# Adding the input by accumulating transfers, and moving the low parts from GpSimd to VectorE, in a window-attention and wavelet block

## Chip, core and metric

The kernel runs on one core of a Trainium2 chip. The metric is the device time of one execution in microseconds (us). The reader needs five engines: TensorE (PE) multiplies matrices, VectorE (DVE) and ScalarE (ACT) work element by element, GpSimd (POOL) does so more slowly and can issue transfers, and SyncE (SP) only issues transfers (DMAs).

## What is computed

The input x is 8 images of 32 channels, 128 x 128, in float32. The reference, cut to its steps:

```
g  = (x - mean_c) / sqrt(var_c + 1e-5)                    # per image and channel
ll, lh, hl, hh = haar(g)                                  # four bands of 64 x 64
filt = relu(conv1x1(relu(conv3x3([lh, hl], w_high1)), w_high2))
v    = dwconv3x3(conv1x1(ll, w_qkv))[v part];  v = v * filt + v
q    = normalised 8x8 windows of roll(ll, -4), 4 heads of 8
out  = softmax((q q^T + bias) * temperature) applied to the windows of v
out  = conv1x1(roll(out, 4), w_proj)
lh2, hl2, hh2 = relu(conv3x3([lh, hl, hh], w_highout))
y    = x + inverse_haar(out, lh2, hl2, hh2)
```

## The kernel before

An image lies in the 128 partitions as 4 quarters of 32 channels, so each partition holds 32 rows of 128 values (4,096 floats) of x. `x_all` has three such places, used in turn. The work goes image by image, eight times. Each engine has its own program, in which `step_image(img, nxt, prev)` writes out by hand the order of its work in one image: `img` is the image whose convolutions and attention run, `nxt` is being prepared, `prev` is being finished. Semaphores join the programs, and each engine works strictly in the order written.

Preparation: VectorE takes the statistics of x (`channel_stats`, 8 instructions and two short ones), TensorE averages them over the quarters (`mean_tile`, for the mean and then for the variance), ScalarE makes the scale from them, and VectorE makes the wavelet sums in four chunks (`dwt`, four instructions a chunk) into `sums`. ScalarE writes the normalised bands as float16 (the high part) into `staged` (`norm_low_low`, `norm_bands`), then scales the bands in `sums` (`scale_bands`). GpSimd subtracts the high part from the scaled band and writes the remainder, also as float16, as the low part (`low_parts`, four instructions a chunk). Transfers then copy `staged` to `stack`, where the convolutions can read all rows with their neighbours: 15 by SyncE (`next_fills`) and 5 by GpSimd (`fill_low`). TensorE multiplies high and low parts with high and low parts of the weights.

TensorE's order in an image: `square_sums`, a wait for the 20 fills, convolution pairs for v and hh, `project` of the image before, pairs for the hidden layer with the mean and the variance of the next image among them, the second halves, then `high`, `filt`, transposes and eight units of attention (`score`, `weigh`). ScalarE evicts results, applies the exponentials (`exp_unit`) and masks the queries (`mask_queries`). VectorE normalises four groups (`normalise_group`).

The residual is added in place: `merge_high` adds the three upper bands to x in `x_all` in four parts between the normalisations, and `merge_low` adds the projection in the next image. SyncE then stores x from there, spread over the image (`store_spread`), and loads the image after next (`load`), also spread, both ahead of `next_fills` in its queue.

Of the kernel before, what the change touches and what calls it, by code (L numbers as in the profile page):

```python
# [33 lines left out]
P = 128  # L34
# [3 lines left out]
NQ = P // C  # L38
# [11 lines left out]
NX = 3  # L50
# [17 lines left out]
BANK_OF = {"ss_0": 0, "ss_1": 1, "v_0": 2, "hh_0": 3, "proj_0": 6, "proj_1": 7, "mean": 6, "h1_0": 4, "h1_1": 5,  # L68
           "var": 7, "v_1": 0, "hh_1": 1, "filt_0": 6, "h1_2": 4, "h1_3": 5, "lh_0": 2, "hl_0": 3, "filt_1": 7, "lh_1": 0,
# [6 lines left out]
TILE_LISTS = {PROLOGUE: list(OF_NEXT), EPILOGUE: list(OF_LAST), 0: [t for t in TILES if t not in OF_LAST],  # L76
# [38 lines left out]
def build(nc, x, temperature, table, w_high1, w_high2, w_highout, w_qkv, w_dw, w_proj, out):  # L115
# [3 lines left out]
    with ExitStack() as ctx:  # L119
# [6 lines left out]
        def sem(name):  # L126
# [3 lines left out]
        x_all = sb("x_all", [P, NX, XQ])  # L130
# [16 lines left out]
        gate = sb("gate", [P, QPIX])  # L147
        v_in = sb("v_in", [P, QPIX])
# [3 lines left out]
        att = sb("att", [P, QPIX])  # L152
        projected = sb("projected", [P, QPIX])
# [28 lines left out]
        w_part = x_all[0:C, 1:NX, :].rearrange("p a b -> p (a b)")[:, 0:CONVS * TAPS * P].rearrange(  # L182
            "p (s t g d c) -> p s t g d c", s=2, t=CONVS // 2 * TAPS, g=2, d=2, c=C)
# [47 lines left out]
        stored = [sem(f"stored{p}") for p in range(NX)]  # L231
# [13 lines left out]
        scaled = sem("scaled")  # L245
# [43 lines left out]
        def uses_until(holder, b):  # L289

            per_image = len([t for t in TILES if BANK_OF[t] == b])
            of_next, of_last = (len([t for t in of if BANK_OF[t] == b]) for of in (OF_NEXT, OF_LAST))
            assert of_next == of_last
            if holder == PROLOGUE:
                return 0
            if holder == EPILOGUE:
                return per_image * B - of_next
            if isinstance(holder.i, int) and holder.i == 0:
                return of_next
            return per_image * holder.i  # L300
# [13 lines left out]
        x_sb = [x_all[:, p, :] for p in range(NX)]  # L314
        x_view = [t.rearrange("p (r a c e) -> p r a c e", a=2, c=HW, e=2) for t in x_sb]
# [33 lines left out]

        block = ctx.enter_context(nc.Block())  # L350

        @block.gpsimd
        def _(pool):
# [8 lines left out]
            def low_parts(img, chunks=range(CH)):  # L362

                for c in chunks:
                    pool.wait_ge(scaled, CH * img.i + (c + 1))
                    rows = slice(CR * c, CR * c + CR)
                    high, low = staged_rows[:, 0, :, rows, 2:PITCH], staged_rows[:, 1, :, rows, 2:PITCH]
                    _, low_high, pair = bands_of(c)
                    for band, whole in ((BAND_LL, low_low_rows[:, rows, :]), (BAND_LH, low_high),
                                        (BAND_HL, pair[:, 0]), (BAND_HH, pair[:, 1])):  # L370
                        last = pool.tensor_tensor(low[:, band], whole, high[:, band], ALU.subtract)  # L371
                    last.then_inc(lowed, 1)
# [51 lines left out]
            low_parts(FIRST)  # L424
# [8 lines left out]
            over_images(step_image)  # L433

        @block.sync
        def _(sp):
            def pieces(q):

                r0 = 2 * (q * QR + SHIFT)
                return [(at, (r0 * W + at) % (H * W)) for at in range(0, XQ, RUN)]  # L440

# [13 lines left out]
            def store(img, q):  # L455

                for at, of in pieces(q):
                    sp.dma_start(out_rows[bass.ds(C * img.i, C), of:of + RUN],
                                 x_sb[img.place][C * q:C * q + C, at:at + RUN]).then_inc(stored[img.place], 16)
# [21 lines left out]

            sp.wait_ge(dve_cleared, 3)
# [6 lines left out]

            def store_spread(img, during):  # L490

                sp.wait_ge(merged, img.i + 1)
                for q in range(NQ):
                    if during is not None and q > 0:
                        wait_tile(sp, during, ("h1_3", "hl_0", "filt_1")[q - 1])
                    store(img, q)
# [10 lines left out]
            def step_image(img, nxt, prev):  # L507
                if prev is not None:
                    store_spread(prev, img)
                after = IMAGES[img.i + 2] if img.i + 2 < B else None  # L510
                if after is not None:
                    need(sp, stored[after.place], 16 * X_DMAS * after.trip)
                    for q in range(NQ):
# [6 lines left out]
            for q in range(NQ):  # L520
                load(IMAGES[1], q)
# [3 lines left out]
            store_spread(LAST, None)  # L525
            for p in range(NX):
                sp.wait_ge(stored[p], 16 * X_DMAS * ((B - 1 - p) // NX + 1))

        @block.scalar
        def _(act):  # L530
# [18 lines left out]
            def scale_bands(img, c):  # L549

                act.wait_ge(normed, CH * img.i + (c + 1))
                nc.scalar.activation(sums[:, c, 1], sums[:, c, 1], ACT.Copy, scale=scale[:, :])
                _, _, pair = bands_of(c)
                nc.scalar.activation(pair[:, 0], pair[:, 0], ACT.Copy, scale=scale[:, :]).then_inc(scaled, 1)  # L554

# [688 lines left out]
```

## Time and profile before

| What | Value |
|---|---|
| time, median of 3 runs | 551.79 us (549.04 to 556.09) |
| the profiled execution, its time | 550.96 us |
| its span, first to last instruction | 549.2 us |
| granted clock of TensorE, mean | 0.957 of full speed |
| TensorE busy | 451.2 us, 82% |
| VectorE busy | 435.3 us, 79% |
| ScalarE busy | 325.4 us, 59% |
| GpSimd busy | 147.7 us, 27% |
| transfers | 52.89 MB, mean 96 GB/s |

A share of busy time is a mean over the whole span. Which engine holds the others up is read from the waits in the order of time.

### The profile page before, as it was taken

The numbers are of one execution on the slowest core, as the hardware profiler recorded it, in microseconds if no ns is written. First come the engines' busy times: TensorE is split into PE (matmuls) and PEld (weight loads), VectorE is DVE, ScalarE is ACT, GpSimd is POOL, SyncE is SP. The second block draws the span as 40 slices with busy tenths as digits, with TensorE's granted clock in tenths as the row PEclk, the third lists the DMA queues.
The fourth block names the chain that finished last, engine by engine and source line by source line (L and its number), as shares of the span: only waits on it lengthen the run. The fifth ranks groups of instructions, "written<-read, shape, count | busy, mean of one in ns | idle before, by whom it ended". The sixth has DMA issues, their size and how long they took to land.

```text
span 549.2 us, 26192 instructions
## 1 busy us (share of the span) xinstructions
PE 451.2 (82%) x12018; PEld 253.7 (46%) x12018; DVE 435.3 (79%) x564; ACT 325.4 (59%) x494; POOL 147.7 (27%) x214
## 2 busy tenths in 40 slices
PE   0106749998999799989998999899997999899950
PEld 0105225553655355545654555445653565355520
DVE  3899175898889969896989798979899798634871
ACT  0473218953897269845994489438972698345520
POOL 7276003340245005410524052402440054100000
PEclk9999979998999899989999999989998999999975
DMA  7004910270177207740586047802872072307006
GB/s 170 6 0 104 214 37 5 79 194 8 40 190 181 67 5 170 181 121 4 134 190 151 4 99 186 189 3 52 202 171 53 5 156 66 97 4 156 4 1 153
DMA packets 25789, 52.89 MB, mean 96 GB/s; under 512 B 8432, under 2 KB 11856, under 8 KB 25680
## 3 DMA queue, kind: packets, MB, share of 16 engines
q1 hardware_dynamic: 23552, 46.71, 36.3%
q0 software_dynamic: 1792, 4.33, 3.2%
q8 instruction: 94, 1.54, 1.2%
q10 hardware_dynamic: 336, 0.19, 0.1%
q14 instruction: 15, 0.12, 0.1%
HBM read 17.08 MB, written 16.78 MB: 62 GB/s over the span
## 4 chain that ended last, share of the span: by engine, by line
PE 45%; SPq 18%; ACT 15%; DVE 9%; DMA 6%; issue 4%; DVEq 0%; ACTq 0%
PE scores L1075 25%; SPq L346 15%; PE bank L1075 8%; ACT quer L649 5%; DMA stack<-staged 4%; ACT probs L630 3%; PE scores L1103 3%; PE group L1165 3%; PE group L1136 3%; DMA x_all<-in_x 2%; SPq L452 2%; ACT values L641 1%; ACT highs L624 1%; DVE inv_sum L974 1%; SPq L446 1%
## 5 line engine op out<-in xcount | busy, mean ns | idle before, releaser
L1075 PE MATMUL scores<-stack,w_conv 64*32 64x512 f16 x4608 | 147.2, 409 | 20.3 <-DMA stack<-staged 20.1
L1075 PEld LDWEIGHTS scores<-stack,w_conv 64*32 64x32 f16 x4608 | 70.8, 98 | 101.5 <-issue 51.2
L371 POOL TENSOR_TENSOR staged<-low_low,staged 128x256 f16<-128x256 f32 x32 | 28.0, 875 | 316.6 <-ACT sums L554 316.6
L630 ACT ACTIVATE probs<-scores,t_unit 128x1024 f32<-128x1024 f32 x64 | 71.1, 1110 | 36.3 <-PE scores L1103 35.9
L371 POOL TENSOR_TENSOR staged<-sums,staged 128x256 f16<-128x256 f32 x96 | 81.4, 873 | 0.0
L1103 PE MATMUL scores<-quer,q_unit 32*64 32x256 f32 x1024 | 69.9, 387 | 1.8 <-ACT quer L649 1.8
L1075 PE MATMUL bank<-stack,w_conv 64*32 64x512 f16 (+1 forms) x2736 | 68.8, 346 | 0.7 <-issue 0.7
L974 DVE RECIPROCAL inv_sum<-group 128x256 f32<-128x256 f32 x32 | 56.1, 1754 | 15.4 <-PE group L1124 15.4
L1075 PEld LDWEIGHTS bank<-stack,w_conv 64*32 64x32 f16 x2736 | 58.4, 92 | 13.7 <-issue 9.2
L748 DVE BATCH_NORM_STATS2 bn<-x_all 128x6 f32<-128x512 f32 x64 | 39.0, 679 | 20.6 <-DMA x_all<-in_x 20.6
L1103 PEld LDWEIGHTS scores<-quer,q_unit 32*64 32x64 f32 x1024 | 32.6, 131 | 37.5 <-issue 23.8
L624 ACT ACTIVATE h<-scores,w_scale 128x512 f32<-128x512 f32 x32 | 20.2, 684 | 41.5 <-PE scores L1075 41.5
L1118 PE MATMUL group<-probs,values 128*32 128x64 f32 x2048 | 41.9, 222 | 3.5 <-ACT probs L630 3.5
L1118 PEld LDWEIGHTS group<-probs,values 128*32 128x32 f32 x2048 | 31.5, 109 | 27.7 <-issue 16.5
L1124 PE MATMUL group<-probs,z_ones 128*32 128x128 f32 x1024 | 40.1, 273 | 0.4 <-issue 0.4
L944 DVE TENSOR_TENSOR x_all<-x_all,projected 128x2048 f32<-128x2048 f32 x16 | 35.9, 2285 | 4.0 <-ACT projected L659 4.0
L931 DVE TENSOR_TENSOR x_all<-x_all,highs 128x1024 f32<-128x1024 f32 x32 | 38.9, 1262 | 0.0
L1095 PE MATMUL scores<-bias_parts,flip_h 128*128 128x512 f16 x128 | 38.6, 384 | 0.0
L585 ACT ACT_TABLE_LOAD x8 | 10.3, 1283 | 43.3 <-DVE q_temp L806 43.3
L924 DVE TENSOR_TENSOR x_all<-x_all,highs 128x2048 f32<-128x2048 f32 x16 | 35.9, 2283 | 0.0
L649 ACT ACTIVATE quer<-q_unit,t_mask 128x1024 f32<-128x1024 f32 x32 | 34.2, 1153 | 0.0
L658 ACT ACTIVATE projected<-group 128x480 f32<-128x480 f32 x16 | 9.1, 572 | 36.7 <-PE group L1136 36.0
(127 smaller groups left out, 635.5 us busy)
## 6 DMA issues: line engine op xcount, KB each, us to landing
x_all<-in_x SPq DMA_DIRECT2D x128, 128.0 KB, 3.5
out<-x_all SPq DMA_DIRECT2D x128, 128.0 KB, 2.7
stack<-staged SPq DMA_DIRECT2D x72, 132.0 KB
stack<-staged POOLq DMA_DIRECT2D x24, 132.0 KB
stack<-staged SPq DMA_DIRECT2D x24, 99.0 KB
stack<-staged SPq DMA_DIRECT2D x24, 33.0 KB
stack<-staged POOLq DMA_DIRECT2D x8, 99.0 KB
stack<-staged POOLq DMA_DIRECT2D x8, 33.0 KB
```

The source lines that it names most:

```text
L346: eng.dma_start(stack[at:at + C, :, y * PITCH:(y + n) * PITCH], staged[C * q:C * q + C, part, 2 * half:2 * half + 2, r * PITCH:(r + n) * P ...
L371: last = pool.tensor_tensor(low[:, band], whole, high[:, band], ALU.subtract)
L630: nc.scalar.activation(probs[:, u % 2], scores[u % 2][:, :, :, :], ACT.Exp, scale=t_unit[:, :]).then_inc(exped, 1)
L649: last = nc.scalar.activation(quer[:, h, :], q_unit[:, :], ACT.Copy, scale=t_mask[:, h:h + 1])
L748: last = nc.vector.bn_stats(bn[:, j, :], x_at[:, 512 * j:512 * j + 512])
L931: last = nc.vector.tensor_tensor(dst, dst, px((lh, hh)[a]), op)
L974: nc.vector.reciprocal(inv_sum[:, :].rearrange("p (w n) -> p w n", n=N), group[b][:, 1, :, :]).then_inc(att_step, 1)
L1075: last = nc.tensor.matmul(bank[BANK_OF[name]][C * t:C * t + C, at:at + HW * rows], w_conv[2 * C * half:2 * C * half + 2 * C, split, pair, ...
L1095: nc.tensor.matmul(scores[b][:, 2 * s:2 * s + 2].rearrange("p w h n -> p w (h n)"), flip_h[:, :], bias_parts[:, :].unsqueeze(1).broadcast_ ...
L1103: last = nc.tensor.matmul(scores[b][N * y:N * y + N, 2 * s + j], keys_win[at:at + C, first + j, y], quer_win[at:at + C, :, first + j, y], ...
L1118: nc.tensor.matmul(group[g % 2][32 * h:32 * h + 32, 0, 2 * e + j, :], values[:, first + j, 2 * pair + s, h, :], probs[:, b, 2 * s + j, h, ...
L1124: last = nc.tensor.matmul(group[g % 2][32 * h:32 * h + 32, 1, 2 * e:2 * e + 2], z_ones[:, s, :], probs[:, b, 2 * s:2 * s + 2, h, :], start ...
```

## The change

x has two places instead of three, and its third one becomes `residual`. The residual y - x is no longer added to x in place. VectorE crosses the bands in four instructions (`cross_bands`, `cross_left`, `cross_low`) and writes the four positions of the result into `residual` (`merge`). GpSimd then issues 16 transfers that read x again from the chip's memory and add it to `residual` on the way (`add_input`), and SyncE stores from there when these have landed. Only the last image is still added in place; its final addition and its stores are cut in two halves, and ScalarE's queue issues half of the stores.

The low parts are made by VectorE, which takes the band before scaling, multiplies and subtracts in one instruction; ScalarE's `scale_bands` is gone. GpSimd has no work on elements left in the loop, but for one tiny instruction before its fills.

The order changes on every engine. The statistics and two of the four wavelet chunks of the image after next go to the end of VectorE's step, between the normalisations. TensorE makes the mean at the head of the image and the variance in the middle of the first pair. ScalarE masks the queries earlier, and does chunk 2 of the preparation before the first exponential. SyncE loads first, then fills, then stores. At the start, the second image is loaded before the first fills.

The core of the diff:

```diff
-NX = 3
+NX = 2
...
-        x_all = sb("x_all", [P, NX, XQ])
+        x_all = sb("x_all", [P, NX + 1, XQ])
...
+        residual = x_all[:, NX, :]
+        residual_view = residual.rearrange("p (r a c e) -> p r a c e", a=2, c=HW, e=2)
...
+            def add_input(img, parts):
+                pool.wait_ge(merged, img.i + 1)
+                for q in parts:
+                    for at, of in pieces(q):
+                        pool.dma_start(residual[C * q:C * q + C, at:at + RUN],
+                                       x_rows[bass.ds(C * img.i, C), of:of + RUN], accum_op=ALU.add
+                                       ).then_inc(added, 16)
...
             def step_image(img, nxt, prev):
+                if prev is not None:
+                    add_input(prev, range(NQ))
                 if nxt is not None:
-                    low_parts(nxt)
                     fill_low(nxt, img)
...
             def step_image(img, nxt, prev):
-                if prev is not None:
-                    store_spread(prev, img)
                 after = IMAGES[img.i + 2] if img.i + 2 < B else None
                 if after is not None:
-                    need(sp, stored[after.place], 16 * X_DMAS * after.trip)
-                    for q in range(NQ):
-                        if q > 0:
-                            sp.wait_ge(scored, UNITS * img.i + (0, 1, 2, 4)[q])
+                    sp.wait_ge(stats, img.i + 1)
+                    sp.wait_ge(split, CH * (img.i + 1))
+                    for q, mark in enumerate(("ss_1", "hh_0", "h1_1", "hh_1")):
+                        wait_tile(sp, img, mark)
                         load(after, q)
                 if nxt is not None:
                     next_fills(nxt, img)
+                if prev is not None:
+                    sp.wait_ge(added, 16 * X_DMAS * (prev.i + 1))
+                    for q in range(NQ):
+                        store(prev, q)
...
+            def low_parts(img, c):
+                dve.wait_ge(normed, CH * img.i + (c + 1))
+                rows = slice(CR * c, CR * c + CR)
+                high, low = staged_rows[:, 0, :, rows, 2:PITCH], staged_rows[:, 1, :, rows, 2:PITCH]
+                _, low_high, pair = bands_of(c)
+                nc.vector.tensor_tensor(low[:, BAND_LL], low_low_rows[:, rows, :], high[:, BAND_LL], ALU.subtract)
+                for band, whole in ((BAND_LH, low_high), (BAND_HL, pair[:, 0]), (BAND_HH, pair[:, 1])):
+                    last = nc.vector.scalar_tensor_tensor(out=low[:, band], in0=whole, scalar=scale[:, :],
+                                                          in1=high[:, band], op0=ALU.mult, op1=ALU.subtract)
+                last.then_inc(lowed, 1)
...
+            def merge(img):
+                need(dve, stored, 16 * X_DMAS * img.i)
+                dve.wait_ge(merge_step, 4 * img.i + 4)
+                for a, (mid, side) in enumerate(((sum_at, highs[:, 0, :]), (projected, left))):
+                    for e, op in ((0, ALU.add), (1, ALU.subtract)):
+                        last = nc.vector.tensor_tensor(residual_view[:, :, a, :, e], px(mid), px(side), op)
+                last.then_inc(merged, 1)
```

VectorE's order in one image after the change, for an image in the middle: mean of the next image, floor of the norms, `cross_left` of the image before, variance, shift, queries, half a band, wavelet chunk 2 of the next image, `cross_low` of the image before, low parts 0, wavelet chunk 3, first gate, half a band, `merge` of the image before, low parts 1, second gate, two half bands, value placement, low parts 2, `cross_bands`, half of the statistics of the image after next, normalisation 0, low parts 3, the other half of the statistics, normalisation 1, wavelet chunk 0, normalisation 2, wavelet chunk 1, normalisation 3.

## Rows read from the trace of the kernel before

**Rows 1.** The page, part 1: busy us, share of the span, instructions.

```profile
PE 451.2 (82%) x12018; PEld 253.7 (46%) x12018; DVE 435.3 (79%) x564; ACT 325.4 (59%) x494; POOL 147.7 (27%) x214
```

**Rows 2.** Stages, convolution start to convolution start: length, busy us of engines, clock, DMA.

```profile
59.87:125.87 66.00, 55.43 (x1478) 30.48 (x1479) 44.97 (x62) 36.47 (x56) 15.08 (x22) 0.95 0.41 95
125.87:184.09 58.22, 54.58 (x1494) 30.68 (x1495) 51.95 (x66) 39.81 (x61) 16.72 (x22) 0.97 0.47 113
...
416.97:474.25 57.28, 54.69 (x1494) 30.79 (x1495) 50.08 (x63) 39.48 (x61) 17.25 (x22) 0.97 0.34 78
474.25:549.20 74.95, 53.85 (x1502) 29.32 (x1502) 36.67 (x35) 27.68 (x38) 0.00 (x0) 0.87 0.26 59
```

**Rows 3.** Timeline at the end of a stage: start, length, engine, operation, idle before.

```profile
226.87 0.71 ACT L547 ACTIVATE staged<-sums,scale 128x512 f16<-128x512 f32 x1
...
227.84 12.66 SPq L346 DMA_DIRECT2D stack<-staged  x15
...
233.50 2.67 POOL L346 DMA_DIRECT2D stack<-staged  x5
...
238.36 1.98 PE L1030 MATMUL bank<-h,h_ones 128*128 128x512 f32 x4
...
240.79 0.42 DVE L979 TENSOR_TENSOR att<-group,inv_sum 128x256 f32<-128x256 f32 x1
...
242.38 4.93 PE L1075 MATMUL scores<-stack,w_conv 64*32 64x512 f16 x112 [2.03 <-DMA stack<-staged]
```

**Rows 4.** Timeline of the same stage, from its convolution start to the attention.

```profile
184.07 4.83 DVE L748 BATCH_NORM_STATS2 bn<-x_all 128x6 f32<-128x512 f32 x8
184.09 5.81 PE L1075 MATMUL scores<-stack,w_conv 64*32 64x512 f16 x144 [2.79 <-DMA stack<-staged]
...
214.87 1.09 PE L1196 MATMUL group<-ident,gate 128*128 128x128 f32 x8
...
216.33 1.40 DVE L781 TENSOR_SCALAR highs<-bank,w_scale 128x512 f32<-128x512 f32 x2
...
216.82 1.09 PE L1103 MATMUL scores<-quer,q_unit 32*64 32x256 f32 x16 [0.43 <-ACT quer L649]
...
219.00 0.50 ACT L546 ACTIVATE staged<-sums,scale 128x256 f16<-128x256 f32 x1
...
221.17 1.09 ACT L630 ACTIVATE probs<-scores,t_unit 128x1024 f32<-128x1024 f32 x1
...
223.47 1.76 DVE L974 RECIPROCAL inv_sum<-group 128x256 f32<-128x256 f32 x1 [1.79 <-PE group L1124]
```

**Rows 5.** Groups of VectorE's instructions in that stage: busy us, mean ns of one.

```profile
L931 DVE TENSOR_TENSOR x_all<-x_all,highs 128x1024 f32<-128x1024 f32 x4 | 4.9, 1254 | 0.0
...
L924 DVE TENSOR_TENSOR x_all<-x_all,highs 128x2048 f32<-128x2048 f32 x2 | 4.5, 2282 | 0.0
...
L795 DVE TENSOR_TENSOR sums<-sums 128x512 f32<-128x512 f32 x4 | 2.8, 692 | 0.1
...
L917 DVE TENSOR_TENSOR highs<-highs 128x1024 f32<-128x1024 f32 x1 | 1.2, 1225 | 0.0
```

**Rows 6.** Groups of instructions over the whole span: GpSimd's subtractions, one short VectorE instruction.

```profile
L371 POOL TENSOR_TENSOR staged<-sums,staged 128x256 f16<-128x256 f32 x96 | 81.4, 873 | 0.0
...
L902 DVE TENSOR_TENSOR bias_low<-highs,bias_parts 64x256 f16<-64x256 f32 x1 | 0.4, 418 | 0.0
```

**Rows 7.** Transfers: one image's stores (timeline), and issue to landing (page, part 6).

```profile
206.19 9.84 SPq L458 DMA_DIRECT2D out<-x_all  x16
...
x_all<-in_x SPq DMA_DIRECT2D x128, 128.0 KB, 3.5
```

**Rows 8.** Timeline of the first image, TensorE's mean product.

```profile
76.13 0.58 PE L1023 MATMUL group<-mv,q_mean 128*128 128x1 f32 x2 [7.58 <-DVE mv L752]
```

**Rows 9.** Timeline of the end: the last addition and the last stores.

```profile
533.19 4.49 DVE L944 TENSOR_TENSOR x_all<-x_all,projected 128x2048 f32<-128x2048 f32 x2 [3.98 <-ACT projected L659]
...
537.71 8.73 SPq L458 DMA_DIRECT2D out<-x_all  x16
```

More of the change, by code:

```diff
@@ L146, in build @@
         h1 = sb("h1", [P, 2, HALF])
-        gate = sb("gate", [P, QPIX])
-        v_in = sb("v_in", [P, QPIX])
+        work = sb("work", [P, 4, QPIX])
+        gate, v_in, att, projected = (work[:, j, :] for j in range(4))
         values = sb("values", [P, WC, NQ, HEADS, 32])
@@ L348, in fill, with pieces, store_last @@
                               ).then_inc(signal, 16)
+        def pieces(q):
+            r0 = 2 * (q * QR + SHIFT)
+            return [(at, (r0 * W + at) % (H * W)) for at in range(0, XQ, RUN)]
+        def store_last(eng, half, side):
+            eng.wait_ge(merged_last, half + 1)
+            for q in (2 * side, 2 * side + 1):
+                for at, of in pieces(q)[2 * half:2 * half + 2]:
+                    eng.dma_start(out_rows[bass.ds(C * LAST.i, C), of:of + RUN],
+                                  x_sb[LAST.place][C * q:C * q + C, at:at + RUN]).then_inc(stored_last[side], 16)
         block = ctx.enter_context(nc.Block())
@@ L360, in then @@
                 pool.wait_ge(cleared, step[0])
[L362 to L372, printed above, removed]
+            def add_input(img, parts):
[5 more added lines that the diff above has]
+                                       ).then_inc(added, 16)
             def fill_low(img, prev):
@@ L677, in step_image @@
                 log_norms(img)
+                if nxt is not None and prev is not None:
+                    log_variance(nxt, img)
+                    invert_deviation(nxt)
+                invert_norms(img)
+                need(act, gated, 2 * img.i)
+                value(0)
+                if nxt is not None and prev is not None:
+                    norm_ready(nxt)
+                    norm_low_low(nxt, 0)
                 if prev is not None:
@@ L729, in _ @@
                 project(EPILOGUE, half)
+            for half in range(2):
+                store_last(act, half, 1)
         @block.vector
@@ new lines, in merge_last_rest, with merge_last_low @@
+            def merge_last_rest(a):
+                dve.wait_ge(last_step, 2)
+                for e, op in ((0, ALU.add), (1, ALU.subtract)):
+                    dst = last_view[:, :, a, :, e]
+                    last = nc.vector.tensor_tensor(dst, dst, px(highs[:, 2 * a, :]), op)
+                last.then_inc(last_step, 1)
+            def merge_last_low(half):
+                wait_evicted(dve, EPILOGUE, f"proj_{half}")
+                dve.wait_ge(last_step, 4)
+                rows = slice(HR * half, HR * half + HR)
+                low = px(projected)[:, rows].unsqueeze(3).broadcast_to([P, HR, HW, 2])
@@ L1067, in conv_pair @@
                 for k in range(TAPS):
-                    if k == TAPS // 2 and between is not None:
-                        between()
+                    if k in between:
+                        between[k]()
                     for split in range(2):
@@ L1150, in hidden @@
                               [(1, names[t % 2], rows[2 * (t % 2) + t // 2]) for t in range(NQ)],
-                              [(0, names[1 - t % 2], rows[2 * (1 - t % 2) + t // 2]) for t in range(NQ)], between)
+                              [(0, names[1 - t % 2], rows[2 * (1 - t % 2) + t // 2]) for t in range(NQ)])
                 def high(half):
```

282 lines of the change are left out of this document (153 added, 129 removed).

## Prediction

> **What bounds the kernel now.** I read the share of each engine first [rows 1]: TensorE is busy 82% of the span, VectorE 79%, ScalarE 59%, GpSimd 27%. So no engine is full by itself and the order of the waits decides. The table by image comes next [rows 2]. I cut the span at the start of each image's first convolution. From 125.87 to 474.25 there are six stages, 348.4 us, 58.06 each, and in each TensorE is busy about 54.7. The first stage has 66.0, and the last one, with what follows it, 74.95. The reader should see three accounts in this: start, six equal stages, end.
>
> Then the seam between two stages [rows 3]. ScalarE ends the last band copy of the next image at 227.58. SyncE starts the fills at 227.84, not earlier because it was issuing loads until then, and needs 12.66 us for 15 transfers, 0.84 each. TensorE has done its last work on the old image at 238.36 + 1.98 = 240.34, and its convolution starts at 242.38 after a wait of 2.03 for the fills. VectorE ends its last normalisation of the old image at 241.21. So the fills end last, but TensorE and VectorE end within 2 us of them. Whatever frees only the fills can gain 2 us a stage, no more.
>
> **The change, part by part.** I write u for microseconds after a convolution's start (184.09 in the profiled stage).
>
> Fills. The loads leave the place ahead of the fills, and the fills leave theirs behind the stores, so SyncE waits only for ScalarE. On ScalarE the copies of chunk 2 go ahead of the first exponential and the scaling passes vanish. Between the first two exponentials this frees the stretch from 219.00 to 221.17, 2.2 us, and one more exponential, 1.1, moves behind the last copy [rows 4]. The last copy thus ends 3.3 earlier and, at the same issue time, the fills land at u = 58.3 - 3.3 = 55.0. If issue is faster it is less.
>
> TensorE. Without the wait for the fills (2.03), the 0.43 for the masked queries [rows 4], which now are made earlier, and about 1 us of pauses that the scaling passes put between exponentials (estimate; bounds 0 and 1.5), a stage costs it 58.06 - 3.5 = 54.6, between 54.2 and 55.6. The mean and variance products move but cost the same.
>
> GpSimd loses its 16 subtractions of about 0.85 us an image [rows 6] and VectorE gets them. The nearest row for one is the subtraction with a 16-bit result of 256 elements, 0.418 us [rows 6]; the other end is GpSimd's own 0.85. I take 0.42, since that row is the same engine, operation and types: 6.7 us an image. VectorE also loses the in-place additions on x, 1.25 to 2.28 us each [rows 5]. It gets instead two crossings of 1,024 elements, two sums with the projection and four strided writes, all like the 1.25 row: some 10 us an image where 16 were. In sum VectorE's work hardly moves, but its place does, and that is the step I trust most.
>
> VectorE's tail. In the stage shown, the last band tile of TensorE is done at u = 30.8. From the eviction of those bands (216.33) to the end of the last normalisation (241.21) VectorE needs 24.9 us, of which 1.8 are a wait [rows 3, 4]. Out of this goes the merge of the high bands: two of 1.23, two of 2.28, four of 1.25, together 12.0; one crossing of 1.23 comes back. In come two of the four chunks of low parts, 8 x 0.42 = 3.4, the statistics of the image after next, 4.83 and 0.5 for its closing pieces [rows 4], and two chunks of wavelet sums, 2 x 4 x 0.69 = 5.6 [rows 5]. The tail is 24.9 - 1.8 - 12.0 + 1.2 + 3.4 + 5.3 + 5.6 = 26.6. Behind it, in order, the new channel mean (0.5 with its hop to TensorE) has to be out before TensorE can make the variance product, which now stands in the middle of the first convolution pair, at 5.81 / 2 = 2.9. So this loop gives 30.8 + 26.6 + 0.5 - 2.9 = 55.0, if the bands are taken as soon as they are there; that VectorE is a little late there, as it is now by 1.4 us [rows 4], I put at 0.6: 55.6. Ahead of the bands VectorE has, in order, the crossings, the wavelet sums and low parts of two chunks each, the gates and the merge: about 26 us of work from u = 4 on, so it arrives about in time, and the merge, which stands some 2.5 us before the end of this, ends near u = 28.
>
> The three limits, 55.0, 54.6 and 55.6, are almost one. I take the largest, 55.6: 58.06 - 55.6 = 2.5 us a stage, six times: 14.8.
>
> Accumulating transfers. No row shows one. The bounds: as quick as a plain one (16 stores of 128 KB are issued in 9.84 us) or each waiting for the one before from issue to landing, 16 x 3.5 = 56 us [rows 7]. I take 19.7, a plain transfer's time twice, because each word has to be read at both ends, and because the 16 plain transfers in the trace overlap. The price is nothing as long as they end in time, and here is the cover: GpSimd issues them once the merge is done, u = 28, and the five low fills that TensorE waits for stand behind them in the same queue. Those need about 0.5 to start, 2.7 to issue [rows 3] and 2 to land (242.38 - 240.50), so they land at 28 + 0.6 + 19.7 + 5.2 = 53.5, just below 55.6. SyncE's stores come behind the fills and have until the next merge. The re-read of x adds 2.1 MB an image.
>
> The Trainium skill, "Collectives: The Full Stack", section "The bandwidth ceiling: the fold count and why AG ≠ RS ≠ AR", says that an addition inside the DMA engines is slower because it needs two source reads on one ring, and gives half the rate of a copy. By it the 16 transfers would need about twice the copy time, an estimate which is the value taken; no run here shows it yet. The five issues of a transfer by GpSimd took 0.53 us each while VectorE was adding [rows 3], so its issue seems not to be held up by VectorE. The Trainium skill, "SBUF — State Buffer", section "SBUF: two separate sides", says that GpSimd cannot write a transfer's descriptors while VectorE holds the port that both share; by that rule the 16 transfers would be stretched through VectorE's busiest part, which is rival (a) by a second cause, and is counted in its chance.
>
> Start. In the first image TensorE stands 7.6 us for the second image's mean, as that image's loads come last [rows 8]. Now they are issued before the fills, and the mean stands later. The low parts put about 0.7 in front of the first convolution. Gain 6.5, bounds 3 and 9.
>
> End. The last addition and the stores run one after the other: 4.49, then 16 issues in 8.73, then 2.8 to the end [rows 9]. In two halves, the first addition begins one projection (1.6 us) earlier; the second ends near 536, and its eight transfers go out by two queues, 4 x 0.55 = 2.2, and land in 2.8: near 541, 8 earlier; if the transfers themselves limit, 2.1 MB after 533 at the rate of 9.84 us, near 544. I take 7.5, bounds 5 and 9.
>
> Sum: 6.5 + 14.8 + 7.5 = 28.8. The span of 549.2 becomes 520.4; 1.76 lie around it in the profiled execution (550.96), and the median stands 0.83 above that one: 523.0.
>
> **The rivals.** (a) The accumulating transfers hold the low fills. The stage is then 28 + 0.6 + 5.2 + X = 33.8 + X, where X is their time for an image. It binds from X = 22 and passes +2% (562.8, a stage of 62.2) from X = 28.4, 74 GB/s. With X = 40 it gives 523 + 6 x 18.2 = 632. For it: one software queue, no row of such a transfer, and VectorE at its busiest beside it. Against: plain transfers of the same shape overlap at 0.6 us each.
> (b) VectorE is the bound: a low part costs GpSimd's 0.85. The tail has eight of them, +3.4 a stage: 523 + 20.6 = 544. Against: the 0.418 row.
> (c) TensorE is reached: VectorE's order leaves gaps, the stage is 54.2: 523 - 8.4 = 515.
> (d) The stage does not move, what the fills gain is lost to the variance product waiting in the pair; only start and end gain: 538.
>
> **How the numbers follow.** Chances: forecast 0.56, (a) 0.18, (b) 0.08, (c) 0.11, (d) 0.07. The range runs from (c) less the better bounds of start and end, 508, to (b) with the worse ones and some of (a), 556, and leaves out most of (a). A measurement of this kernel tells 2% (11 us) from no change: forecast, (c) and (d) are faster, 0.73 with a share of (d) taken off; same 0.09; slower 0.18.
>
> **What would show it.** Right: stages of about 55.6; TensorE's wait at the seam under 1 us; a low part near 0.42; the last low fill landing before u = 54; a first stage near 59; the end near 67. Wrong: a stage whose seam wait is put down to the fills issued by GpSimd, or accumulating transfers that are still under way when the fills start.

## The result and the profile after

The changed kernel takes 515.96 us (median of 4, 514.23 to 516.89) where the kernel before takes 550.64 on the same chip. The ratio is 0.935, with a 95% interval from 0.928 to 0.942: faster. 523.0 was forecast, so the sign and the range held, and the working missed by 7 us. The profiled execution took 516.89, with a span of 514.8. Ratios are taken over fast executions alone, which leaves two of the four of `tail_short` (below) out of its ratio.

Part 1 of the page after stands against [rows 1].

```profile
PE 441.1 (86%) x12018; PEld 249.2 (48%) x12018; DVE 417.4 (81%) x680; ACT 291.7 (57%) x432; POOL 123.5 (24%) x198
```

VectorE's busy time falls by 18 us (435.3 before), although the low parts bring it 54.2 (below). Of GpSimd's 123.5 us, 88.9 are now the issue of accumulating transfers.

The table by image, convolution start to convolution start, has the columns of [rows 2]: length, busy us of the engines in the order PE, PEld, DVE, ACT, POOL, granted clock, share of the DMA engines, GB/s.

```profile
57.66:110.54 52.88, 51.70 (x1481) 29.62 (x1480) 47.74 (x86) 36.68 (x51) 2.85 (x6) 1.00 0.34 84
110.54:166.43 55.89, 53.40 (x1495) 29.88 (x1494) 49.30 (x80) 35.33 (x53) 15.63 (x22) 1.00 0.55 122
166.43:226.81 60.38, 57.03 (x1494) 31.29 (x1494) 49.12 (x79) 35.21 (x53) 15.62 (x22) 0.94 0.76 164
226.81:279.51 52.70, 52.49 (x1496) 29.79 (x1496) 47.15 (x78) 35.32 (x53) 15.62 (x22) 1.00 0.66 143
279.51:333.98 54.47, 53.31 (x1497) 29.77 (x1496) 48.41 (x79) 35.22 (x53) 15.62 (x22) 1.00 0.72 157
333.98:388.97 54.99, 53.22 (x1495) 29.86 (x1495) 49.59 (x80) 35.32 (x53) 15.62 (x22) 1.00 0.77 162
388.97:447.67 58.70, 53.64 (x1493) 30.05 (x1492) 39.20 (x62) 35.33 (x53) 15.62 (x22) 1.00 0.57 120
447.67:514.80 67.13, 53.41 (x1503) 29.25 (x1502) 41.56 (x43) 27.48 (x38) 12.70 (x16) 0.92 0.50 113
```

The three accounts read from it: up to 110.54 (125.87 before) 15.3 us are gained; the six middle stages take 337.1 instead of 348.4, 56.19 each, and gain 11.2; the last stage gains 7.8. Together 34.3, where 28.8 were forecast. But the six are no longer alike. Four lie between 52.7 and 55.9, two at 58.7 and 60.4.

One seam between stages, in the timeline of after, answers to [rows 3] (start, length, what; in brackets the idle time before it). The transfers are seen as the time of their issue.

```profile
306.53 12.70 POOL L383 DMA_DIRECT2D x_all<-in_x  x16 [35.63 <-DVE x_all L957]
...
318.95 12.04 SPq L349 DMA_DIRECT2D stack<-staged  x15
...
321.90 0.19 POOL L393 TENSOR_TENSOR idle<-eps 128x1 f32<-128x1 f32 x1 [2.67 <-issue]
...
322.44 2.73 POOL L349 DMA_DIRECT2D stack<-staged  x5 [0.35 <-issue]
...
331.91 1.96 PE L1108 MATMUL bank<-h,h_ones 128*128 128x512 f32 x4
...
333.98 1.96 PE L1153 MATMUL scores<-stack,w_conv 64*32 64x512 f16 x64
...
336.60 0.38 PE L1101 MATMUL scores<-qvar,q_mean 128*128 128x1 f32 x2 [0.66 <-DVE qvar L764]
```

TensorE's convolution starts without a wait for the fills, which was 2.03 us; a short wait for VectorE's variance is left. GpSimd issues the 16 accumulating transfers in 12.70 us and is then idle for 2.67: the low fills wait for the last low part, not for those transfers. Their issue ends at 325.17, 8.8 us before the next convolution.

VectorE's groups of the low parts (operation, count, busy us, mean ns):

```profile
L798 DVE SCALAR_TENSOR_TENSOR staged<-sums,scale,staged 128x256 f16<-128x256 f32 x96 | 40.7, 481 | 0.0
...
L796 DVE TENSOR_TENSOR staged<-low_low,staged 128x256 f16<-128x256 f32 x32 | 13.5, 421 | 0.2
```

The two long stages hold something that the kernel before hardly has (0.4 us at most in its middle stages). This is TensorE's timeline in the attention of the stage from 388.97, its weight loads and the rows between left out:

```profile
427.10 0.42 PE L1202 MATMUL group<-probs,z_ones 128*32 128x128 f32 x6 [1.73 <-issue]
...
433.39 0.62 PE L1202 MATMUL group<-probs,z_ones 128*32 128x128 f32 x10 [0.93 <-issue]
...
440.14 0.64 PE L1202 MATMUL group<-probs,z_ones 128*32 128x128 f32 x15 [1.31 <-issue]
...
445.53 0.30 PE L1202 MATMUL group<-probs,z_ones 128*32 128x128 f32 x1 [0.87 <-issue]
```

TensorE stands in the middle of a row of equal products, each time with nothing that the profile could name ("issue"). In the stage from 166.43 one such pause lasts 2.29, before 207.34. The table of short windows around it (columns as above) shows its second price:

```profile
204.00:206.00 2.00, 1.05 (x52) 0.88 (x49) 1.99 (x4) 1.98 (x4) 1.34 (x2) 1.00 0.98 174
206.00:208.00 2.00, 0.66 (x2) 0.10 (x1) 1.97 (x3) 0.39 (x1) 0.00 (x0) 0.85 0.87 159
208.00:210.00 2.00, 2.00 (x17) 0.80 (x16) 2.00 (x6) 0.00 (x0) 0.21 (x2) 0.50 0.95 232
...
212.00:214.00 2.00, 2.00 (x18) 0.77 (x18) 0.13 (x1) 0.00 (x0) 0.71 (x2) 0.50 0.92 219
214.00:216.00 2.00, 2.00 (x62) 1.09 (x54) 0.24 (x1) 1.11 (x1) 0.00 (x0) 0.94 1.05 249
```

After the pause the granted clock is 0.50 for 6 us, which is 1.2 GHz instead of 2.4, and that stage's products take 57.03 us where the stage ahead took 53.40 for as many. Beside this pause the DMA engines are nearly full (0.98, then 0.87). So the question for the experiments was what the accumulating transfers cost, and through what.

### The profile page after: what moved, and what is told of

It reads as the page before. It is cut to its first block, busy times and chain, and to the rows that moved or that the text cites. A ratio compares the mean times of both kernels' runs of the same rounds, so it can differ in the third digit from the quotient of the medians.

```text
span 514.8 us, 26265 instructions
## 1 busy us (share of the span) xinstructions
PE 441.1 (86%) x12018; PEld 249.2 (48%) x12018; DVE 417.4 (81%) x680; ACT 291.7 (57%) x432; POOL 123.5 (24%) x198
## 3 DMA queue, kind: packets, MB, share of 16 engines
q8 instruction: 94, 1.54, 1.3%
## 4 chain that ended last, share of the span: by engine, by line
PE 58%; DVE 27%; issue 5%; SPq 4%; ACT 3%; DMA 2%; DVEq 0%; ACTq 0%
PE scores L1153 21%; PE bank L1153 12%; PE scores L1181 6%; DVE inv_sum L1019 5%; DVE bn L750 4%; PE scores L1173 3%; PE group L1196 3%; PE group L1214 3%; PE group L1243 3%; DVE staged L798 3%; PE group L1202 2%; SPq L349 2%; DVE sums L813 2%; PE bank L1108 2%; DVE sums L809 2%
## 5 line engine op out<-in xcount | busy, mean ns | idle before, releaser
L383 POOL DMA_DIRECT2D x_all<-in_x x112 | 88.9, 2878 | 254.8 <-DVE x_all L957 254.8
L1153 PE MATMUL scores<-stack,w_conv 64*32 64x512 f16 x4608 | 134.1, 380 | 1.2 <-issue 0.7
L1153 PEld LDWEIGHTS scores<-stack,w_conv 64*32 64x32 f16 x4608 | 64.4, 92 | 74.9 <-issue 17.9
L1181 PE MATMUL scores<-quer,q_unit 32*64 32x256 f32 x1024 | 71.4, 393 | 0.0
L1202 PE MATMUL group<-probs,z_ones 128*32 128x128 f32 x1024 | 41.6, 275 | 4.8 <-issue 4.8
L798 DVE SCALAR_TENSOR_TENSOR staged<-sums,scale,staged 128x256 f16<-128x256 f32 x96 | 40.7, 481 | 0.0
L1202 PEld LDWEIGHTS group<-probs,z_ones 128*32 128x32 f32 x1024 | 26.8, 111 | 5.9 <-issue 5.8
L787 DVE TENSOR_SCALAR highs<-bank,w_scale 128x512 f32<-128x512 f32 x24 | 17.2, 746 | 13.1 <-PE bank L1153 13.1
L393 POOL TENSOR_TENSOR idle<-eps 128x1 f32<-128x1 f32 x8 | 1.5, 190 | 98.3 <-issue 66.0
L809 DVE TENSOR_TENSOR sums<-x_all 128x512 f32<-128x512 f32 x32 | 24.0, 751 | 0.0
```

Of the source, the lines that this page charges most:

```text
L383: pool.dma_start(residual[C * q:C * q + C, at:at + RUN], x_rows[bass.ds(C * img.i, C), of:of + RUN], accum_op=ALU.add).then_inc(added, 16)
L798: last = nc.vector.scalar_tensor_tensor(out=low[:, band], in0=whole, scalar=scale[:, :], in1=high[:, band], op0=ALU.mult, op1=ALU.subtract)
L809: nc.vector.tensor_tensor(sums[:, c, 1], xv[:, rows, :, 0], xv[:, rows, :, 1], ALU.subtract).then_inc(dwt_step, 1)
L1153: last = nc.tensor.matmul(bank[BANK_OF[name]][C * t:C * t + C, at:at + HW * rows], w_conv[2 * C * half:2 * C * half + 2 * C, split, pair, ...
L1181: last = nc.tensor.matmul(scores[b][N * y:N * y + N, 2 * s + j], keys_win[at:at + C, first + j, y], quer_win[at:at + C, :, first + j, y], ...
L1202: last = nc.tensor.matmul(group[g % 2][32 * h:32 * h + 32, 1, 2 * e:2 * e + 2], z_ones[:, s, :], probs[:, b, 2 * s:2 * s + 2, h, :], start ...
```

## The experiments

Stage means below are over the six middle stages of the profiled execution, as above. The kernel before took 551.6 to 552.9 beside them.

**no_add.** The accumulating transfers are left out, so that seven images of the output lack x, and SyncE's stores wait for the merge alone.

```diff
-                if prev is not None:
-                    add_input(prev, range(NQ))
...
-                    sp.wait_ge(added, 16 * X_DMAS * (prev.i + 1))
+                    sp.wait_ge(merged, prev.i + 1)
```

> The changed kernel without the accumulating transfers: the output of images 0 to 6 lacks x. Theory A (the added traffic costs time in the attention: in two of the six stages, of 60.4 and 58.7 us, TensorE stood several times with nothing that the profile shows ahead of it, while the transfer engines were busy over 0.95 of the time): these pauses are gone, the six stages are all 52.5 to 55 us and their mean falls from 56.2 to about 54, so the whole gains some 10 to 13 us (about 504). Theory B (the transfers are wholly hidden, the long stages come from something else, such as TensorE's own instruction stream): the mean stage stays near 56.2 and the whole within 3 us of 516.

Measured: 507.7 us, ratio 0.919 (0.914 to 0.924), stages of 53.6 to 54.8, mean 54.28. TensorE's waits, in us, times and longest one:

```profile
PE scores L1098 <- DVE qvar L761: 5.0, 7, 0.9
...
PE scores L1150 <- issue: 0.4, 1, 0.4
```

The pauses are gone, and so are the long stages. The transfers cost 9 to 13 us: the changed kernel's ratio is 0.935, and 0.942 when it was measured again (below), against 0.919, each of some 552 us. In the profiles it is 1.9 a stage (1.7 by the repeat). What is left at every seam is the variance.

**double_add.** A second set of 16 accumulating transfers, into a place nobody reads, right behind the first.

```diff
                     add_input(prev, range(NQ))
+                    need(pool, spared, 16 * X_DMAS * prev.i)
+                    for q in range(NQ):
+                        for at, of in pieces(q):
+                            pool.dma_start(spare[C * q:C * q + C, at:at + RUN],
+                                           x_rows[bass.ds(C * prev.i, C), of:of + RUN], accum_op=ALU.add
+                                           ).then_inc(spared, 16)
```

> The changed kernel with a second set of 16 accumulating transfers an image, into a spare buffer, behind the first set and ahead of GpSimd's low fills. One set takes 16.3 us from its first issue to the last landing where it is alone (last image). By the prediction's formula a stage is then at least 27 (end of the merge) + 0.6 + 32.6 + 3 to 5 = 63 to 65 us, the wait at the seam is for the fills, and the whole is near 516 + 6 x 8 = 564, the other side of the kernel before. Rival: the transfer queue lets the two sets overlap further (limit by issue only, 0.8 us each), the low fills go out at 27 + 25 = 52 and the stage grows by 2 to 4 us: 530 to 540.

Measured: 565.21, ratio 1.022 (1.014 to 1.029), stages of 62.0 to 65.1, mean 64.1. TensorE's waits, then the timeline of one seam:

```profile
PE scores L1165 <- DMA stack<-staged: 20.5, 4, 7.1
...
PE group L1208 <- issue: 9.6, 6, 3.2
PE group L1214 <- issue: 9.3, 7, 2.5
```

```profile
208.99 17.33 POOL L451 DMA_DIRECT2D spare<-in_x  x16
215.15 20.10 SPq L352 DMA_DIRECT2D stack<-staged  x15
...
221.61 7.57 POOL L352 DMA_DIRECT2D stack<-staged  x5
...
238.83 3.37 PE L1165 MATMUL scores<-stack,w_conv 64*32 64x512 f16 x64 [3.22 <-DMA stack<-staged]
```

The size is near what rival (a) gives, but the place is another, so that agreement is luck. GpSimd's low fills are all issued by 229.18. SyncE's 15, in a queue of their own, take 20.10 us instead of 12.04 and end at 235.25, so they are what TensorE waits for. The pauses double too, from 9.7 to about 19 us.

**fill_first.** GpSimd issues the low fills ahead of the accumulating transfers.

```diff
-                if prev is not None:
-                    add_input(prev, range(NQ))
                 if nxt is not None:
                     fill_low(nxt, img)
+                if prev is not None:
+                    add_input(prev, range(NQ))
```

> The changed kernel with GpSimd's five low fills ahead of its 16 accumulating transfers, which then run over the seam and the next convolutions instead of the attention. If the pauses need the transfers beside the attention's many short instructions, they go and the stage is 54 to 55 (506 to 511), as long as the stores and the loads behind them, some 20 us later than now, still come in time for the next statistics at u = 35 or so. Rival: the loads come too late, VectorE waits for x before its statistics, and a stage is 57 to 60 (520 to 540).

Measured: 564.02, ratio 1.020 (1.014 to 1.027), stage mean 63.34. Both expected times were wrong. The timeline of one seam:

```profile
214.19 16.36 SPq L349 DMA_DIRECT2D stack<-staged  x15
...
217.73 2.73 POOL L349 DMA_DIRECT2D stack<-staged  x5 [0.37 <-issue]
220.44 12.72 POOL L383 DMA_DIRECT2D x_all<-in_x  x16
...
237.20 3.62 PE L1153 MATMUL scores<-stack,w_conv 64*32 64x512 f16 x64 [8.07 <-DMA stack<-staged]
```

The transfers now run beside SyncE's fills on the same DMA engines; these take 16.36 to issue, and TensorE waits 8.07, in all 47.2 us at seven seams. The pauses in the attention did go, as the first expectation had it: the sum over the execution is 1.7 us instead of 9.7. The rival's reason does not show either: VectorE waits for x only before the first image. **fill_first_tail** adds the shorter tail of the next experiment to it:

> Both moves together, low fills ahead of the accumulating transfers and the second wavelet chunk out of VectorE's tail. If both theories hold, a stage is TensorE's own 52.5 to 53.5 and the whole 497 to 503; if the pauses follow the transfers into the convolutions, 510 to 516; if the loads come too late, as for the former.

It took 563.26, stage mean 63.47: with the fills last, VectorE's tail is worth nothing.

**tail_short** and **tail_no_add.** The second wavelet chunk leaves VectorE's tail for the place behind the variance; the second kernel has no accumulating transfers besides.

```diff
                         take_variance(img)
+                        dwt(nxt, range(1, 2))
                         channel_affine(nxt)
...
-                if after is not None:
-                    dwt(after, range(1, 2))
```

> The changed kernel with the second wavelet chunk moved from VectorE's tail (between the last two normalisations) to the next image, between the variance and the shift, where VectorE now stands 3 us for ScalarE's scale. Loop theory (VectorE's tail sets the stages in which TensorE waits for the variance's input, 0.66 to 0.85 us in four of them): the tail is 2.8 us shorter, these waits vanish, such stages fall from 54.4 to 55 to TensorE's own 52.7, and the whole gains 5 to 9 us. Rival (the fills or the pauses in the attention set the stage): the waits for the variance vanish but the stages keep their length, within 2 us in all.

> Without the accumulating transfers (images 0 to 6 lack x) and with the second wavelet chunk moved out of VectorE's tail. The kernel without the transfers alone has six even stages, 54.28 on the mean, with a wait for the variance's input of 0.6 to 0.9 us in each of seven. Loop theory: the tail is 2.8 us shorter, the waits go and the stages fall to TensorE's own 52.5 to 53; the whole gains 8 to 11 us over the kernel without the transfers (507.7): 497 to 500. Rival (fills or TensorE set the stage already): the stages stay within 0.5 of 54.3, and only the wait is gone.

tail_short took 511.42 to 519.89, median 516.26, ratio 0.928 (0.920 to 0.936). In its profile the wait for the variance falls from 2.8 to 0.5 us while the pauses grow from 9.7 to 11.0, so its time does not tell what VectorE's tail is worth. tail_no_add took 502.12 (501.62 to 502.41), ratio 0.909 (0.903 to 0.916), stage mean 53.52, with this for the variance:

```profile
PE scores L1097 <- DVE qvar L761: 0.5, 1, 0.5
```

Against no_add that is 5.6 us less, and the wait for the variance falls from 5.0 to 0.5. So VectorE's loop did bind there, by under 1 us a stage, and behind it stands TensorE's own work at 53.5.

**plain_load.** The same transfers without the addition, so that they overwrite.

```diff
-                                       x_rows[bass.ds(C * img.i, C), of:of + RUN], accum_op=ALU.add
+                                       x_rows[bass.ds(C * img.i, C), of:of + RUN]
```

> The changed kernel with GpSimd's 16 transfers as plain ones, which write x over the residual: images 0 to 6 give x alone, without the block's result. Same issue place, same bytes. If the pauses of TensorE come from the adding (each word read at two ends, engines busy 0.9 and more at 129 GB/s), they vanish, the mean stage is 54.3 to 54.8 and the whole 507 to 511. If they come from any traffic beside the attention, the mean stage stays at 55.5 to 56.5 and the whole at 514 to 518.

Measured: 517.11, ratio 0.937 (0.931 to 0.943), stage mean 56.12. One image's issues, in GpSimd's timeline:

```profile
198.55 7.73 POOL L383 DMA_DIRECT2D x_all<-in_x  x16 [39.77 <-DVE x_all L957]
```

They are issued in 7.73 us instead of 12.70, yet pauses of 8.2 us in the attention remain and the time is that of the changed kernel. So it is not the addition that costs: the same bytes in the same queue cost as much without it.

**load_late.** The second image's loads go behind the first fills again.

```diff
-            for q in range(NQ):
-                load(IMAGES[1], q)
             sp.wait_ge(dve_cleared, 3)
...
+            for q in range(NQ):
+                load(IMAGES[1], q)
             sp.wait_ge(bias_ready, 1)
```

> The changed kernel with the second image loaded behind the first fills, as in the kernel before. If the start gained by the order of the loads (the prediction's reason), the first stage grows by some 5 to 8 us, from 52.9 to 58 to 61, and so does the whole. Rival: the mean of the second image now stands 15 us later on TensorE and would have covered the loads anyway; the start then moves by less than 2 us.

Measured: 524.41, ratio 0.950 (0.945 to 0.956); first stage 59.26 instead of 52.88, the middle ones 55.88. The order of the loads is worth 6.4 us at the start.

**again, merge_early, merge_early_tail.** The changed kernel once more, and two with `merge` right behind `cross_low`, so that the transfers start near u = 20, beside the convolutions; the last has the short tail too.

```diff
                     cross_low(prev, img)
+                    merge(prev)
+                take_high(img, 2, 1)
...
-                take_high(img, 2, 1)
-                if prev is not None:
-                    merge(prev)
```

> The changed kernel once more, unchanged, as the measure for the two that follow on the same chip: 514 to 518, a ratio of 0.93 to 0.94 to the kernel before, mean stage 55.5 to 56.5 with some stages of 58 and more.

> The changed kernel with VectorE's merge right behind the crossing with the projection, ahead of low parts 0, wavelet chunk 3 and the first gate, so that the accumulating transfers start at u = 20 instead of 27 and lie beside the convolutions, where TensorE needs a block of 256 instructions in some 5 us, not beside the attention, where it needs one in some 3. Theory (the pauses are waits for TensorE's own instructions, fetched through the busy transfer engines): the pauses in the attention get rarer or shorter, the mean stage falls from 56.2 to 54.3 to 55, the whole gains 6 to 10 us. Rival (any neighbour of the transfers pays alike, or the loads of x at u = 6 to 18 now crowd them): the pauses go into the convolutions and the whole stays within 3 us; VectorE's other work is as long as before.

> The same with the second wavelet chunk also out of VectorE's tail. If both hold, the mean stage is 53.2 to 54, as without the transfers at all (53.5), and the whole 501 to 506, 10 to 15 us under the changed kernel. If the pauses stay, 509 to 515.

Measured: again 518.79 (ratio 0.942, 0.937 to 0.947; stages 55.93), merge_early 524.90 (0.953, 0.946 to 0.959; 57.37), merge_early_tail 526.21 (0.955, 0.950 to 0.960; 56.47). That the convolutions would hide the traffic fell, and so did the rival's 3 us: merge_early is 6 us slower than the repeat. The waits of merge_early show the pauses in the lines of the convolutions (L1152), where there were few:

```profile
PE bank L1152 <- issue: 8.5, 8, 1.7
```

**paced.** As merge_early_tail, with the transfers in four groups of four, the later three held until TensorE reaches given tiles.

```diff
                 for q in parts:
+                    if q in (1, 2):
+                        wait_tile(pool, during, ("hl_0", "hl_1")[q - 1])
+                    elif q == 3:
+                        pool.wait_ge(scored, UNITS * during.i + 2)
```

> The kernel with the early merge and the shorter tail, and with the 16 accumulating transfers issued in four groups of four: at the merge (u = 20), after the lower band pair (26), after the upper one (31) and after two units of scores (35), so that the transfer engines are busy some 0.5 to 0.6 of the time between u = 20 and 39 instead of 0.95 for 16 us, and are free again when the fills start at 40. If TensorE's pauses come from full transfer engines (a block of its instructions has to queue), they shrink to under 0.3 us each, the mean stage is 53.5 to 54.3 and the whole 502 to 508. If any accumulating transfer beside the fetch costs it, the pauses keep their sum, now spread, and the whole is 514 to 526 as before.

Measured: 519.01, ratio 0.943 (0.938 to 0.948), stage mean 56.94. It is 7 us better than merge_early_tail and no better than the changed kernel. TensorE's waits:

```profile
PE bank L1155 <- issue: 7.0, 7, 2.3
PE group L1204 <- issue: 3.6, 5, 0.9
...
PE scores L1155 <- DMA stack<-staged: 1.4, 4, 0.5
```

Groups of four still bring pauses, 15.3 us in all as in merge_early_tail, and TensorE waits for the fills again at four seams. The expectation's second half came: spreading the transfers spreads the pauses and keeps their sum. No kernel with the whole computation was clearly better than the changed one.

## Why the prediction was right, and where it was not

**Fills.** Right: TensorE's wait for them at the seam is gone [rows 3], as forecast (under 1 us).

**Low parts.** Right: 0.42 us for the subtraction, 0.48 for the form with the scale, against 0.42 taken from [rows 6]. Rival (b), 0.85, is out.

**Accumulating transfers, their time.** 19.7 was taken. From the first issue of the last image's (470.12) to the first store that waits for all 16 (486.42) it is 16.3 us. The merge ended at u = 26.7 instead of 28. Landing at u = 53.5 was too late a forecast for the low fills: they are issued by u = 45.7.

The Trainium skill, "Collectives: The Full Stack", section "The bandwidth ceiling: the fold count and why AG ≠ RS ≠ AR", gives an addition in the DMA engines half a copy's rate. Here the factor is smaller: 16 issues took 12.70 us with the addition and 7.73 in plain_load, a factor of 1.6, and from the first issue of the last image's to the first store that waits for all 16 it is 16.3 against 12.5, a factor of 1.3.

**Their price.** This is the step that failed: "The price is nothing as long as they end in time". They ended in time and cost 1.9 us a stage (56.19 against 54.28). The price is paid by TensorE, in pauses beside busy DMA engines and in the clock that falls after a long one. That the transfers cause the pauses is shown, by no_add, plain_load and double_add. What TensorE waits for can be read from the trace. Between the four pauses above it made 128, 127 and 128 products, each with its weight load, that is about 256 instructions each time; and the page's table of queues has an instruction queue whose packets are 16 KB each (1.54 MB in 94), one for about every 256 of TensorE's 24,036 instructions:

```profile
q8 instruction: 94, 1.54, 1.3%
```

The times of these packets say more. The changed kernel has eight pauses over 0.6 us. At each, the count of TensorE's recorded instructions leaves the same remainder when divided by 256, within 1, and each ends 1.3 to 1.6 us after one of these packets has ended: the one ahead of 427.10 ran from 424.71 to 425.61. Those eight packets began 2.2 to 5.5 us after TensorE had passed the last such count; for the others the median is 1.1. In all the runs' traces together 80 pauses are over 0.6 us, and every one lies at that remainder, within 2, and ends 1.1 to 1.7 us after a packet. So TensorE stands there for its next block of instructions, which came late. No run changes the number of instructions, and none shows what holds the packet back.

Busy DMA engines alone do not do it. The kernel before has SyncE's 16 loads beside the attention, and no_add has its stores and loads beside the convolutions (columns as above):

```profile
218.00:228.00 10.00, 9.75 (x252) 5.38 (x254) 8.10 (x10) 9.90 (x17) 2.69 (x4) 1.00 0.78 197
```

```profile
333.00:343.00 10.00, 10.00 (x331) 5.47 (x323) 6.09 (x12) 8.87 (x16) 0.00 (x0) 1.00 0.89 223
```

These move more bytes a second than GpSimd's transfers do (160 GB/s from 196 to 205 in the changed kernel, at a share of 0.96), and no pause in the middle stages of either kernel is over 0.4 us. What differs is the queue, and a somewhat lower share. No run reads x again through SyncE, so whether that would be free is not known.

The Trainium skill, "Runtime: NRT & Kernel Launch", section "Instruction fetch mechanics", says that a sequencer fetches its instructions in blocks of 16 KiB, 256 of them, through a DMA queue of its own, and that this is mostly hidden. The block size agrees with the spacing here. Hidden it mostly is, but not always: eight of the 94 packets came with a pause over 0.6 us.

**Middle stages.** 14.8 was forecast, 11.2 came. VectorE's loop, 55.6, was set too long by 1.3 (54.28 in no_add, where it binds) and TensorE's limit, 54.6, by 1.1 (53.52 in tail_no_add); the missing 1.9 made up for part of it. That the stage of 56.2 came near 55.6 is luck, two errors against each other, and not the loop. In the loop the 0.6 for a VectorE that comes late was not there: in the stage from 279.51 it stood 1.67 us for the bands before 310.00, and its tail took 26.2 where 26.6 was worked out. In TensorE's limit the wait for the fills was taken off, but not the slow products behind it. The 144 products at 184.09 took 5.81 [rows 4], and 5.8 in each of the other five stages; in after, at the seam above, they take 1.96 + 2.39 = 4.35. The granted clock of before beside them was 0.71 (columns as above):

```profile
184.09:189.90 5.81, 5.81 (x148) 2.98 (x152) 5.78 (x12) 2.34 (x2) 0.00 (x0) 0.71 0.01 3
```

Rival (c), 54.2 a stage, is about what the kernel would do if the transfers were free.

**Start.** 6.5 was forecast, 15.3 came: the largest miss. The first convolution begins 2.2 us earlier, where 0.7 later was expected. The work ahead of it does end 0.8 later (57.7 instead of 56.9), but TensorE's wait of 2.96 for the first fills, which the working left out, is gone; SyncE issues them from 29.43 instead of 46.95. load_late, at 57.88, shows it is not the loads. The first stage is 13.1 shorter. Of this 7.6 is the wait for the mean [rows 8], as forecast, and 2.35 the wait for the fills at the stage's end, which the working counted for the six middle stages alone. The rest is TensorE's pace. The timeline of before:

```profile
59.87 8.68 PE L1075 MATMUL scores<-stack,w_conv 64*32 64x512 f16 x208 [2.96 <-DMA stack<-staged]
...
76.64 3.64 PE L1075 MATMUL scores<-stack,w_conv 64*32 64x512 f16 x80
...
125.87 5.81 PE L1075 MATMUL scores<-stack,w_conv 64*32 64x512 f16 x144 [2.35 <-DMA stack<-staged]
```

The timeline of after:

```profile
57.66 8.13 PE L1153 MATMUL scores<-stack,w_conv 64*32 64x512 f16 x288
...
336.91 2.39 PE L1153 MATMUL scores<-stack,w_conv 64*32 64x512 f16 x80
```

The first 208 products took 8.68 where after's pace gives 5.9, so 2.8 are gained; why they were slow stays open, as the clock is given as 1.00 there. The 80 products behind the wait for the mean took 3.64 where 80 take 2.39 at full clock, so 1.25 are gained. There the granted clock of the kernel before was 0.79 (a window of 8 us, columns as above):

```profile
76.00:84.00 8.00, 7.87 (x227) 5.38 (x235) 6.44 (x15) 3.61 (x6) 0.00 (x0) 0.79 0.02 4
```

The clock after is 1.00 through the whole first stage. 7.6 + 2.35 + 2.8 + 1.25 make 14.0; a new wait of 0.94 for VectorE before 82.11 goes off, and 13.1 is left.

**End.** 7.5 forecast, 7.8 measured, and here too two misses cancel: the last addition begins 3.4 us earlier in its stage, where 1.6 was forecast, and from there to the end it takes 11.6 us, where some 9.4 were worked out. The last addition and the stores, in the timeline of after, stand against [rows 9]:

```profile
503.23 4.63 DVE L989 TENSOR_TENSOR x_all<-x_all,work 128x1024 f32<-128x1024 f32 x4 [2.59 <-ACT work L657]
505.62 5.62 SPq L363 DMA_DIRECT2D out<-x_all  x8
505.62 5.70 ACTq L363 DMA_DIRECT2D out<-x_all  x8
```

Half of the stores go out beside the second half of the addition, by two queues at once.

**Rival (a).** It did not happen in the changed kernel, and its mechanism was placed wrongly. It had the low fills held in GpSimd's queue; double_add and fill_first show that SyncE's fills, in another queue, are held as well while the DMA engines are full (a share of 0.99 and more from 220 to 237 in fill_first). Putting the fills ahead in the queue makes it worse, since it moves the transfers onto them. Its second cause did not show: beside VectorE's work the 16 issues took 12.7 us in each of seven images. One sign of being wrong did come. The transfers were still under way when the fills started: at the seam above SyncE's first fill is issued at 318.95, GpSimd's last transfer of the 16 at the end of 12.70 us, 319.23. No wait of TensorE for the fills followed.

**Range.** The lower end, 508, does not follow from its terms: 515 less the 2.5 and 1.5 of the better bounds is 511. The measured time lies above both.

## What to carry to other kernels

Traffic that nobody waits for is not free for that reason: ask what else runs in its window, first the transfers that do gate the next stage, in whatever queue, and then TensorE's own stream of instructions. Ask also by which queue it goes: here SyncE's loads and stores left no such pauses. When a wait is removed, price also the cold clock behind it and the same seam at every other place where it occurs. A stage that comes out as forecast still has to be taken apart: here a loop set too long and a cost left out nearly cancelled.

## What the runs showed of the hardware

- Pauses of TensorE of 0.7 to 2.3 us beside GpSimd's transfers, at multiples of 256 of its instructions, each ending 1.3 to 1.6 us after a 16 KB packet of the instruction queue; up to 3.2 us with twice the transfers; without them none above 0.4 us in no_add and 0.8 in tail_no_add.
- SyncE's plain loads and stores at a DMA share of 0.78 (kernel before) and 0.89 (no_add) left TensorE no pause over 0.4 us.
- An accumulating transfer of 128 KB is issued by GpSimd every 0.79 us and a plain one every 0.48, while VectorE works beside it; 16 of them take 16.3 and 12.5 us until they have landed.
- SyncE's 15 fills take 12.0 to 14.2 us to issue in the changed kernel, 16.4 at the seam of fill_first, beside 16 accumulating transfers, and 20.1 at that of double_add, behind and beside 32.
- In the kernel before, the 15 of VectorE's 32 additions from x into `sums` (L790) that ran beside GpSimd's subtractions took 1.03 to 1.18 us, and the 17 that ran beside none 0.63 to 0.88. With GpSimd off element work the mean of such an addition fell from 0.90 to 0.75.
